# A vision tower on one core: GpSimd's wavelet splits in other slots, norms one slot later, a scale factor moved

## What was changed

The split of a pair moves ten slots earlier (its deepest level nine), into slots 8 to 12 of sixteen, and its load of x twelve slots earlier. Both norms move one slot later. The factor N_SCALE is no longer multiplied into rstd on GpSimd; the transposed rows are multiplied by it where ACT and VectorE split them into fp16 parts.

```diff
-OFF = dict(load_h=-7, ln1_stats=-5, ln1_rstd=-4, ln1_norm=-3, tr1=-1, n1_out=0, ...
+OFF = dict(load_h=-7, ln1_stats=-5, ln1_rstd=-4, ln1_norm=-2, tr1=-1, n1_out=0, ...
-           ln2_stats=36, ln2_rstd=37, ln2_norm=38, tr2=40, n2_out=41, ...
+           ln2_stats=36, ln2_rstd=37, ln2_norm=39, tr2=40, n2_out=41, ...
-TOFF = dict(x_load=-33, wave_cols=-30, wave_rows=-29, wave_2=-28, wave_3=-27, dot0=-28, ...
+TOFF = dict(x_load=-45, wave_cols=-40, wave_rows=-39, wave_2=-38, wave_3=-36, dot0=-28, ...
...
-                def inverse_std(mv, ve, rs, chain, chain2, i, done):
+                def inverse_std(mv, ve, rs, chain, i, done):
                     ve = ve[:, i % 2]
                     nc.gpsimd.tensor_tensor(ve, mv[:, i % 2, :, 1], eps[:], ALU.add).then_inc(chain, 1)
                     pool.wait_ge(chain, i + 1)
-                    nc.gpsimd.tensor_tensor(ve, ve, minus_half[:], ALU.pow).then_inc(chain2, 1)
-                    pool.wait_ge(chain2, i + 1)
-                    nc.gpsimd.tensor_tensor(rs[:, i % 2], ve, n_scale[:], ALU.mult).then_inc(done, 1)
+                    nc.gpsimd.tensor_tensor(rs[:, i % 2], ve, minus_half[:], ALU.pow).then_inc(done, 1)
...
                         nc.scalar.activation(n1t[:, i % 2, 0].rearrange("p e t -> p (e t)"), general("tr1"),
-                                             copy).then_inc(S["n1_hi"], 1)
+                                             copy, scale=N_SCALE).then_inc(S["n1_hi"], 1)
...
-                        V.tensor_tensor(n1t[:, i % 2, 1].rearrange("p e t -> p (e t)"), general("tr1"),
-                                        n1t[:, i % 2, 0].rearrange("p e t -> p (e t)"), ALU.subtract).then_inc(S["n1_lo"], 1)
+                        V.scalar_tensor_tensor(out=n1t[:, i % 2, 1].rearrange("p e t -> p (e t)"), in0=general("tr1"),
+                                               scalar=N_SCALE, in1=n1t[:, i % 2, 0].rearrange("p e t -> p (e t)"),
+                                               op0=ALU.mult, op1=ALU.subtract).then_inc(S["n1_lo"], 1)
```

More of the change, by code:

```diff
@@ L43 @@
 D1, D2, D3, DA = 0, 768, 960, 1008
-OFF = dict(load_h=-7, ln1_stats=-5, ln1_rstd=-4, ln1_norm=-3, tr1=-1, n1_out=0, qt=1, q_out=2, kt=2, k_out=3, put_q=3, put_k=4,
+OFF = dict(load_h=-7, ln1_stats=-5, ln1_rstd=-4, ln1_norm=-2, tr1=-1, n1_out=0, qt=1, q_out=2, kt=2, k_out=3, put_q=3, put_k=4,
            get_q=5, get_k=6, v=7, v_out=8, sa=10, top=18, mt=20, row=20, sb=23, pv=25, tb=26, half0=29, half1=33, res=34,
-           ln2_stats=36, ln2_rstd=37, ln2_norm=38, tr2=40, n2_out=41, up0=43, up1=44, up2=45, up3=46, relu0=44, relu1=45,
+           ln2_stats=36, ln2_rstd=37, ln2_norm=39, tr2=40, n2_out=41, up0=43, up1=44, up2=45, up3=46, relu0=44, relu1=45,
            relu2=46, relu3=47, down=48, mlp=49, out_add=50, store=51)
@@ L52 @@
 FRONT_SHIFT = {1: -6, 3: -4}
-TOFF = dict(x_load=-33, wave_cols=-30, wave_rows=-29, wave_2=-28, wave_3=-27, dot0=-28, dot1=-26, dot2=-25, dots_2=-22,
+TOFF = dict(x_load=-45, wave_cols=-40, wave_rows=-39, wave_2=-38, wave_3=-36, dot0=-28, dot1=-26, dot2=-25, dots_2=-22,
             dots_3=-20, sums=-18, logits=-18, expo=-17, gates=-17, scale_deep=-16, scale_1_0=-15, scale_1_1=-14,
@@ L161, in build @@
         minus_half = sb("minus_half", [P, 2])
-        n_scale = sb("n_scale", [P, 2])
         eps = sb("eps", [P, 2])
@@ L276, in build @@
             "scaled_deep", "merged",
-            "stats1", "eps1", "scale1", "rstd1_ready", "n1_ready", "tr1_done", "n1_hi", "n1_lo",
+            "stats1", "eps1", "rstd1_ready", "n1_ready", "tr1_done", "n1_hi", "n1_lo",
             "qt_done", "kt_done", "q_hi", "k_hi", "q_lo", "k_lo", "v_done", "vals_ready",
@@ L280, in build @@
             "sb_done", "exp_done", "pv_done", "heads_t_ready", "tb_done", "att_half", "h2_ready",
-            "stats2_ready", "eps2", "scale2", "rstd2_ready", "n2_ready", "tr2_done", "n2_hi", "n2_lo",
+            "stats2_ready", "eps2", "rstd2_ready", "n2_ready", "tr2_done", "n2_hi", "n2_lo",
             "up_done", "relu_done", "down_done", "mlp_ready", "final_ready")}
@@ L492, in _ @@
                 nc.gpsimd.memset(eps[:], EPS)
-                nc.gpsimd.memset(n_scale[:], N_SCALE)
                 nc.gpsimd.memset(vals[:], 0.0)
@@ L528, in body @@
                             pool.wait_ge(S["n1_ready"], i - 1)
-                        inverse_std(mean_var, var_eps, rstd, S["eps1"], S["scale1"], i, S["rstd1_ready"])
+                        inverse_std(mean_var, var_eps, rstd, S["eps1"], i, S["rstd1_ready"])
                     if (i := image_at(slot, "ln2_rstd")) is not None:
@@ L533, in body @@
                             pool.wait_ge(S["n2_ready"], i - 1)
-                        inverse_std(mean_var2, var_eps2, rstd2, S["eps2"], S["scale2"], i, S["rstd2_ready"])
+                        inverse_std(mean_var2, var_eps2, rstd2, S["eps2"], i, S["rstd2_ready"])
                     if (i := image_at(slot, "row")) is not None:
@@ L588, in body @@
                         nc.scalar.activation(n2t[:, 0].rearrange("p e t -> p (e t)"), general("tr2"),
-                                             copy).then_inc(S["n2_hi"], 1)
+                                             copy, scale=N_SCALE).then_inc(S["n2_hi"], 1)
                     for n in range(4):
@@ L768, in body @@
                         dve.wait_ge(S["n1_hi"], i + 1)
-                        V.tensor_tensor(n1t[:, i % 2, 1].rearrange("p e t -> p (e t)"), general("tr1"),
-                                        n1t[:, i % 2, 0].rearrange("p e t -> p (e t)"), ALU.subtract).then_inc(S["n1_lo"], 1)
+                        V.scalar_tensor_tensor(out=n1t[:, i % 2, 1].rearrange("p e t -> p (e t)"), in0=general("tr1"),
+                                               scalar=N_SCALE, in1=n1t[:, i % 2, 0].rearrange("p e t -> p (e t)"),
+                                               op0=ALU.mult, op1=ALU.subtract).then_inc(S["n1_lo"], 1)
                     if (i := image_at(slot, "n2_out")) is not None:
                         dve.wait_ge(S["n2_hi"], i + 1)
-                        V.tensor_tensor(n2t[:, 1].rearrange("p e t -> p (e t)"), general("tr2"),
-                                        n2t[:, 0].rearrange("p e t -> p (e t)"), ALU.subtract).then_inc(S["n2_lo"], 1)
+                        V.scalar_tensor_tensor(out=n2t[:, 1].rearrange("p e t -> p (e t)"), in0=general("tr2"),
+                                               scalar=N_SCALE, in1=n2t[:, 0].rearrange("p e t -> p (e t)"),
+                                               op0=ALU.mult, op1=ALU.subtract).then_inc(S["n2_lo"], 1)
                     for t, name in enumerate("qk"):
```

## What the kernel has to compute

```python
# 16 images of 256 x 256: a three-level Haar transform, gated bands, and back
cur = img
for _ in range(3):
    cur, h, v, d = _dwt2(cur)
    details.append((h, v, d))
aw = sigmoid(cur.reshape(B, -1) @ Wa + ba)
rec = cur * aw[:, :, None]
for (h, v, d), (Wd, bd) in zip(reversed(details), det_params):
    w = softmax(stack([h, v, d], axis=1).reshape(B, -1) @ Wd + bd)
    rec = _idwt2(rec, h * w[:, 0], v * w[:, 1], d * w[:, 2])
h = rec                                   # 256 rows (tokens) of 256 features
h = h + windowed_attention(_layernorm(h)) # 16 heads, window 64, chunks +-1
h = h + ffn(_layernorm(h))                # 256 -> 1024 -> 256, quantised
def _layernorm(x, eps=1e-05):
    return (x - mean(x)) / sqrt(var(x) + eps)
```

## Where the time went without the edit

| | |
|---|---|
| median of 3 executions | 510.1 us (507.37 to 511.44) |
| profiled execution, its own time | 506.03 us |
| its span in the profile | 504.2 us |
| PE / DVE / ACT / POOL busy | 399.9 / 317.1 / 264.7 / 219.3 us |
| splits on POOL (L302 to L309), seven pairs | 65.6 us busy, 9.4 us a pair |
| POOL waiting at the residual add (L548) for DVE | 102.3 us in 15 waits |
| POOL waiting at the rstd (L518) for DVE's statistics | 71.5 us in 11 waits |
| DVE waiting at the second norm (L820) for rstd (L522) | 18.6 us in 6 waits |
| PE waiting at the scores (L914) for DVE's reduction (L763) | 32.6 us in 22 waits |

### Its profile

How to read it: one execution, slowest core, us unless ns; L and a number is a source line. 1 busy time by engine, 2 the same in 40 slices (tenths; PEclk the granted TensorE clock), 3 DMA queues, 4 the chain that set the end, 5 groups by cost and what they waited for, 6 DMA issues and landing times.

```text
span 504.2 us, 12252 instructions
## 1 busy us (share of the span) xinstructions
PE 399.9 (79%) x4533; PEld 255.0 (51%) x4533; DVE 317.1 (63%) x854; ACT 264.7 (52%) x500; POOL 219.3 (43%) x422
## 2 busy tenths in 40 slices
PE   0004935884977999799979997999999999888974
PEld 0002512342434665466546664666666666555663
DVE  6896478574566866687657765877667665552230
ACT  1013212342653678277736773677575756677633
POOL 9805913931495139533963297318211110212130
PEclk9999965686676999899989998999999999999999
DMA  8531490256041444134514442344452323000011
GB/s 337 227 93 44 126 266 14 82 157 183 22 127 43 132 132 138 45 109 155 148 39 126 144 127 63 108 127 127 127 161 62 116 55 116 23 22 2 23 32 35
DMA packets 52158, 53.13 MB, mean 105 GB/s; under 512 B 4465, under 2 KB 46065, under 8 KB 51825
## 3 DMA queue, kind: packets, MB, share of 16 engines
q1 hardware_dynamic: 52098, 52.34, 34.9%
HBM read 31.20 MB, written 22.17 MB: 106 GB/s over the span
## 4 chain that ended last, share of the span: by engine, by line
issue 33%; PE 22%; POOL 19%; DVE 10%; POOLq 6%; DMA 4%; DVEq 2%; SPq 1%; ACT 0%
PE ps_g L903 9%; POOL var_eps L520 3%; PE ps_g L1058 3%; PE ps_h L931 3%; DVE dot_junk L833 2%; PE ps_a L914 2%; DMA h<-h_dram 2%; PE ps_b L922 2%; POOL low_in L308 2%; DVE tops L763 2%; POOLq L370 2%; POOL high L316 1%; POOL high_in L309 1%; POOL low L317 1%; POOL det L305 1%
## 5 line engine op out<-in xcount | busy, mean ns | idle before, releaser
L763 DVE TENSOR_REDUCE tops<-ps_a 128x10 f32<-128x640 f32 x128 | 105.2, 822 | 59.5 <-PE ps_a L914 57.8
L608 ACT ACTIVATE probs<-ps_b,exp_scale 128x768 f32<-128x768 f32 x128 | 115.2, 900 | 31.4 <-PE ps_b L922 31.2
L903 PE MATMUL ps_g<-wqkv_sb,w 128*128 128x256 f16 x768 | 93.9, 273 | 2.8 <-DVE wqkv_sb L773 2.8
L597 ACT ACTIVATE wqkv_sb<-ps_g,small_sb,w_scales 128x256 fp8e4<-128x256 f32 x128 | 65.3, 560 | 34.6 <-PE ps_g L903 34.2
L903 PEld LDWEIGHTS ps_g<-wqkv_sb,w 128*128 128x128 f16 x768 | 71.4, 98 | 21.2 <-issue 8.5
L914 PE MATMUL ps_a<-stack_k,stack_q 48*64 48x128 f16 (+1 forms) x1024 | 45.6, 256 | 32.6 <-DVE tops L763 32.6
L548 POOL TENSOR_TENSOR w_raw<-w_raw,h 128x512 f32<-128x512 f32 x16 | 20.3, 1268 | 102.4 <-DVE w_raw L796 102.3
L903 PE MATMUL ps_g<-n1t,wqkv 128*128 128x256 f16 x384 | 64.1, 313 | 0.0
L931 PE MATMUL ps_h<-probs,vals 128*32 128x192 f32 x1024 | 58.1, 347 | 0.0
L914 PEld LDWEIGHTS ps_a<-stack_k,stack_q 48*64 48x64 f16 x1024 | 19.4, 110 | 61.7 <-DVE tops L763 40.0
L922 PE MATMUL ps_b<-stack_q,stack_k 53*128 53x192 f16 x512 | 44.7, 254 | 1.6 <-ACT probs L608 1.6
(11 more groups left out here) (141 smaller groups left out, 623.6 us busy)
## 6 DMA issues: line engine op xcount, KB each, us to landing
stack_q<-qk_dram SPq DMA_DIRECT2D x16, 512.0 KB, 3.8
stack_k<-qk_dram SPq DMA_DIRECT2D x16, 512.0 KB, 4.5
qk_dram<-parts_q SPq DMA_DIRECT2D x48, 128.0 KB, 2.0
qk_dram<-parts_k SPq DMA_DIRECT2D x48, 128.0 KB, 2.0
xb<-x SPq DMA_DIRECT2D x8, 512.0 KB, 5.9
h_dram<-merged SPq DMA_DIRECT2D x32, 128.0 KB, 2.6
h<-h_dram SPq DMA_DIRECT2D x32, 128.0 KB, 4.2
out<-w_sb SPq DMA_DIRECT2D x16, 128.0 KB, 1.9
```

The lines of the kernel that those rows point to most:

```text
L597: last = nc.scalar.activation(hid_q[:, f, :], general(f"up{n}")[:, (f % 2) * TOK:(f % 2 + 1) * TOK], ACT.Relu, bias=b1[:, f:f + 1], scale= ...
L608: nc.scalar.activation(probs[:, j % 4], ps_b[:, :, 0:2 * SPAN], ACT.Exp, scale=exp_scale[:, 0:1]).then_inc(S["exp_done"], 1)
L763: V.tensor_reduce(tops[:, i % 2, j::DUOS, 1:6], ps_a[:, :, 0:5 * W].rearrange("p g (c t) -> p g c t", c=5), AX_X, ALU.max).then_inc(S["max ...
L903: last = mm(dst, weights(a, k), tokens(b, k), start=(bias is None and n == 0 and k == 0), stop=(n == len(HI_LO) - 1 and k == 1))
```

## Expected

TensorE was taken to set the pace from 150 us, stalled once a round behind GpSimd's crowded merge and split. Some 16 us from four rounds plus 12 us in the start made 28 us: 482 us, range 469 to 497.

## Measured

Faster: a run takes 5.7% less time than it did.

The changed kernel takes 481.13 us (median of 4 executions, 478.92 to 481.76) against 510.06 us for the kernel before on the same chip (507.37 to 511.44): a ratio of 0.9431 with a 95% interval of 0.9382 to 0.948.

The account below looks back on a forecast made before the run.

Parts of the forecast that it names:

- one stall in each round of sixteen slots: From 150 us: GpSimd's rstd chains queue behind merge and split; VectorE's norm waits 3.86 us, TensorE then 2.96 us.
- The merges, which the prediction kept on the path: GpSimd's merges, with ACT's scaling and the loads of h, were to stay on the path; no size given.
- the split must go where GpSimd idles: A pair's split, 9.4 us, leaves GpSimd's crowded half for its idle place, asking for no later result than before.
- The six idle microseconds of the prediction: Ahead of the crowded merge and split, GpSimd was said to have six microseconds with no work at all.
- the norm's extra slot and the shorter rstd chain: The norm gets one more slot and each rstd chain on GpSimd loses a 0.20 us multiplication.
- four rounds of 4 us: From 150 to 350 us, four rounds lose about 4 us each of TensorE's time, some 16 us.
- 12 us in the start: Start: 9.4 us once more and part of it again in the next round, where TensorE loses 12.4 us; counted 12.
- 9.4 us from the merge of pair 1 and the reload of h behind it: In the start both lie on the chain, with the next split woven between; moving that split gains 9.4 us.
- The way it could have been slower: Pair 2's early split holds back GpSimd's first rstd, later splits the residual add: about 516 us; slower by over 1%, 0.05.

## Review

### Why the prediction was right

The main cause is GpSimd's order: most of the next pair's split (twelve of its eighteen operations, about 7 of 9.4 us) stood in GpSimd's program ahead of the rstd that VectorE's second norm waits for, and TensorE waits in turn for VectorE. With the splits moved alone, norms and factor as before, the kernel took 479.91 us, 0.9377 of the kernel before in the same runs; the whole change took 481.13 us, 0.9431 of it. With the whole change and a useless second split put back into the old slots it took 505.43 us, a ratio of 0.992.

**That one stall in each round of sixteen slots holds TensorE back, and that the split in GpSimd's queue causes it.** Right. From the start of a residual add GpSimd needed 18.4 us to the second rstd (185.37 to 203.79 us), and VectorE stood at its norm 14.6 us after that start (203.82 us less its wait of 3.86 us). With the split gone GpSimd needs 11.8 us, the norm no longer waits, and a round of sixteen slots falls from 51.3 to 46.6 us. The merges, which the prediction kept on the path, left it too: of the chain of work that ended last GpSimd held 19% before and holds 3% now.

**That the split must go where GpSimd idles.** The effect was right, with another stretch than the one shown. The six idle microseconds of the prediction (228 to 234 us) lie ahead of the merge, and GpSimd still idles there. The split went behind the merge, where GpSimd had little to do as well: 1.79 us of work from 210 to 216 us in the kernel before. That the split must be early is not so: with the splits moved four slots later than before instead, directly behind the second rstd, the kernel took 478.76 us and a round 46.1 us. What the three kernels at 479 to 481 us share is that no split stands ahead of rstd; how idle the place behind it must be, no run shows.

**That the norm's extra slot and the shorter rstd chain are part of the gain.** Not needed with the splits moved. With the norms moved alone the kernel took 504.34 us, 0.9848 of the kernel before (0.9776 to 0.992), and with norms and factor but not the splits 501.38 us, 0.9786 (0.9714 to 0.9857). So in the crowded kernel they win something, some 8 and 11 us, but far less than the splits. With one slot more VectorE still waited 3.3 us for rstd: it came to the norm 1.1 us later, and rstd came half a microsecond later too. Once the splits are out of the way, neither adds anything that can be measured: the ratio to the kernel before is 0.9377 with the splits alone (0.9304 to 0.945) and 0.9431 with all three (0.9382 to 0.948). Whether the factor alone is worth a microsecond a round in the crowded kernel stays open; rounds of 50.9 and 49.5 us suggest it, but the intervals of the two times overlap.

**The sum, four rounds of 4 us and 12 us in the start, 28 us.** The total came out (28.9 us by the medians, 24.2 us between the traces), but its two terms were off in opposite directions, so that it came out this close is in part luck. The four stalls are there: in the trace before VectorE waits 3.80, 3.86, 3.46 and 3.86 us for the second rstd, until 151, 204, 255 and 307 us. From the residual add of image 0 to that of image 7, which holds all four, the kernel won 18.7 us and not 16; ahead of it 7.2 us and not 12. The three rounds from image 1 to image 7 gave 15.3 us, about 5.1 each. The 4 us of the prediction were TensorE's idle time; it left out that TensorE also ran slower after each stall. From 250 to 300 us its granted clock was 0.97 before and 1.00 after, which on 46.08 us of work is 1.4 us. Of 3.9 us of idle time in the same 50 us 0.7 us stayed. That makes 4.6 us in 50, an estimate of 4.7 us a round.

**The start, 9.4 us from the merge of pair 1 and the reload of h behind it.** Mis-sized. The merge's last step came 5.1 us earlier, not 9.4, since the merge started 1.3 us later and then waited 2.87 us for ACT's scaling. Its store was issued 2.9 us earlier, behind q's and k's transfers in SyncE's order, and the statistics that read the reloaded rows started 2.5 us earlier (72.93 against 75.43 us). The 7.2 us at the residual add of image 0 and the 10.6 us at that of image 1 were gathered over the next rounds too, where the last steps of the merges of pairs 2 and 3 start 5.0 and 16.4 us earlier. The splits alone brought image 1 forward by 8.2 us, the norms alone by 1.5 us; which waits make up the rest between 2.5 and 7.2 us, no run takes apart.

**The way it could have been slower: the early split of pair 2 holding back the first norms.** A piece of it came true. GpSimd waited 2.59 us for that pair's x, its operations took up to 1.76 us where 1.04 is usual, and the rstd of image 1 was done at 44.41 instead of 41.84 us. The merge of pair 1 then started 1.3 us later than before. The rest of the start won more than that.

### What to carry to other kernels

When a fast, tiny operation on a helper engine feeds the engine that keeps the pace, look at what stands ahead of it in the helper's program, and add it up from the last point where the helper waited: here it took 18.4 us to a result that was wanted after 14.6. Here it was enough to move the bulk behind the small operation, whether for a later pair (ten slots earlier) or for the same one (four slots later); giving the consumer one more slot was not, and left 3.3 of 3.86 us of the wait. To size such a stall, count the idle time of the engine that keeps the pace, and the clock that it loses after each stall.

### What the runs showed of the hardware

Some operations of VectorE and GpSimd took longer where both engines worked on SBUF at once. In the kernel after, the timelines of both engines at one place:

```profile
185.38 2.56 POOL L319 TENSOR_TENSOR merged<-low,high 128x512 f32<-128x512 f32 x2
...
186.08 2.01 DVE L818 TENSOR_SCALAR n<-h,mean_var,rstd 128x256 f32<-128x256 f32 x2
...
188.01 0.95 DVE L831 CUSTOM_DVE_ANT_0 dot_junk<-det,wtok_sb 128x768 f32<-128x768 f32 x1
188.18 1.67 POOL L307 TENSOR_TENSOR low_in<-xb 128x512 f32<-128x512 f32 x1 [0.24 <-issue]
```

The two norms take 2.01 us while the two merge operations run; elsewhere such a pair takes 0.73 us, as at 203.82 us in the kernel before. The split's first operation takes 1.67 us instead of 1.04 us: the dot beside it ends at 188.96 us, and the rest, 0.89 us, is about the whole length of an undisturbed operation. So it looks like a wait for the other engine's whole operation and not like sharing. The Trainium skill's page SBUF — State Buffer, section "SBUF: two separate sides", says that the port pair these two engines share "is an exclusive lock, not a bandwidth split", held for the whole instruction by the one that starts first; a VectorE operation with two inputs in SBUF, such as the dot, takes part in it against a GpSimd operation that reads SBUF. The trace agrees to about 0.15 us for the dot and the split's first operation, of which the dot started first (188.01 against 188.18 us).

Moving the splits changed which operations meet. Over the span the first norms rose from 426 to 597 ns each, and the seven splits' busy time from 65.6 to 72.7 us. With the splits moved alone it was the second norms that rose instead, from 442 to 641 ns. What this costs no run shows by itself; it did not keep these two kernels from 481.13 and 479.91 us.

TensorE's granted clock fell after a stall and came back later. In the kernel before TensorE did nothing from 204 to 206 us, with a clock of 1.00 still; in the following stretches of 2 us the clock was 0.78, 0.50 (1.2 GHz, the lower of its two levels) and 0.86, and from 212 to 252 us it was 1.00 (2.4 GHz) again. The window of six us that holds the stall:

```profile
204.00:210.00 6.00, 3.12 (x25) 2.02 (x26) 5.03 (x10) 0.90 (x1) 5.06 (x7) 0.76 0.00 0
```
